# Masking the softmax weights on GpSimd in half of the quads and on TensorE in the other half, with the five instruction lists written anew

## The chip, the core and the metric

The kernel runs on one core of a Trainium2 chip. The core has five engines that work side by side: TensorE (PE, matrix products; its weight loads are shown as PEld), VectorE (DVE), ScalarE (ACT), GpSimd (POOL) and SyncE (SP), which here only issues DMAs. Each engine runs its own list of instructions strictly in order, and the engines wait for one another on semaphores. The metric is the device time of one execution in microseconds (us); lower is better.

## The reference

`x` holds 128 sequences of 128 rows with 128 features, `adj` is one 128 x 128 matrix whose zeros mean "no edge". Two blocks follow one another, each with a residual sum and a layer norm:

```python
x = _layernorm(x + _L0_gnn_ref(x, adj, ...))
x = _layernorm(x + _L1_gnn_ref(x, L1_gnn_W, adj))
```

The first block is two graph convolutions, `relu(adj @ (x @ Wg + bg))` twice, and after them four LSTMs in turn, which run over windows of 1, 2, 3 and 4 rows; the last hidden state of a window replaces its last row. The second block is attention with 4 heads of 32 features, masked by the graph:

```python
qkv = h @ W                                   # q, k, v for 4 heads
mask = jnp.where(adj == 0, -jnp.inf, 0.0)
scores = q @ k.T / np.sqrt(32) + mask
out = softmax(scores) @ v
```

So a softmax weight must be exactly zero wherever `adj` is zero.

## The kernel before

**Tiling.** The 128 sequences are 8 groups of 16; a group is 4 quads of 4 sequences. A quad is one 128 x 512 tile (4 x 128 columns), which fills one of the 8 PSUM banks. float32 values are carried through TensorE as a float16 high part and a low part, so most products are three matmuls (hi x hi, lo x hi, hi x lo). The groups overlap: while one is in its LSTMs, the attention of the one or two groups before it is worked off.

**Pieces.** All work is cut into pieces, and for every engine a table `ORDER` lists its pieces in the order of execution. A word such as `5e12/0` is group 5, piece `e`, quad 1, sequence 2, in PSUM bank 0. On TensorE: `g` graph product (k = 0 to 3), `c` the gates of an LSTM unit (unit A to V; gates 0, 2, 1, 3), `o` turns the hidden state back, `t` turns the normalised rows, `q`, `k`, `v` projections, `s` scores for the row maximum, `h` turns the row maximum, `e` the scores for the exponential, `m` weights times values. Units A to D are the LSTM over windows of one row (512 columns each), E to H of two rows (512), I to N of three rows (336 columns), O to V of four rows (256 columns); from the second row of a window on, a gate takes six matmuls, before that three. Unit V is a group's last. After it come `o` for the last two quads, the residual sum and norm 1, and the group's attention.

**What follows an `e` piece.** ScalarE takes the exponential from PSUM into `prob_t` (L1017). Then the low part of the weights is made (`prob_lo`), and only after that may TensorE's `m` piece (L939 to L941) run. Zero weights where there is no edge come about in one of two ways:

- GpSimd's piece `f` (`prob_kept`, L744 and L747): it multiplies the bits of the exponentials by a 0/1 matrix and then subtracts the high part.
- TensorE's mask: if a (group, quad, sequence) has no `f` piece, `expo` first adds a large negative number to the masked scores (L920), and the low part is a plain subtraction, piece `e` of GpSimd (L735) or of VectorE (L1170).

```python
masked_here = (g, "f", q, b) not in COUNT.get("prob_kept", {})
if masked_here:
    pe.matmul(o, identb[:], mask_t[:, None, :].to_broadcast([P, HEADS, T]),
              start=True, stop=False, skip_group_check=True)
```

Before, all 112 tiles of groups 0 to 6 take piece `f`, and the 16 tiles of group 7 take the mask.

**Norms.** Norm 1 and norm 2 take sums on VectorE (L1144), a chain of small operations on GpSimd (`b` for norm 1, `C` for norm 2; L681 to L700; the last of them, `offset`, is needed only where ScalarE normalises), and the normalising itself: four operations of 128 x 128 per quad, on GpSimd for norm 1 (L727, piece `x`), on ScalarE for norm 2 (L1027, piece `r`). Group 7 has its own short form (`n`, `N`; L709 to L716). Piece `m` on GpSimd adds the attention's result to the residual (L762).

The order in which the program's pieces stand was fixed ahead of time in the table; nothing is decided while it runs.

Of the kernel before, what the change touches and what calls it, by code (L numbers as in the profile page):

```python
# [63 lines left out]
def units_before(u):  # L64
# [8 lines left out]
        0g00/0 0g10/1 0g01/2 0g11/3 0g02/4 0g12/5 0g03/6 0g13/7 0cA0/0 0g20/1 0g30/2 0cA2/3 0g21/4 0cA3/5 0g31/6  # L73
        0g22/7 0g32/1 0g23/2 0cB0/3 0g33/4 0cB2/6 0cB3/0 0cC0/7 1g00/1 1g10/5 0cC2/2 1g01/6 0cC3/4 1g11/3 1g02/1
        0cE0/2 1g12/5 0cE2/6 1g03/0 0cE3/3 0cD0/7 1g13/1 1g20/5 0cD2/6 0cD3/4 1cA0/2 1g30/0 1cA2/1 1g21/6 1cA3/3
        0cG0/5 1g31/7 0cG2/0 1g32/1 0cG1/6 1g22/4 1g33/2 0cG3/7 0cF0/0 2g10/3 0cF2/1 1g23/6 2g11/4 0cF3/5 1cB0/2
        2g12/3 2g00/1 1cB2/0 1cB3/7 1cC0/4 2g13/6 1cC2/3 2g01/1 1cC3/0 0cI0/5 2g30/2 2g02/3 0cI2/6 2g31/1 0cI3/2
        0cH0/7 2g32/4 0cH2/3 2g03/6 0cH1/1 0cH3/5 0cK0/0 2g20/4 0cK2/2 0cK1/3 2g21/6 0cK3/1 0cJ0/7 2g22/4 0cJ2/2
        0cJ3/5 1cE0/3 2g23/6 1cE2/0 1cE3/4 0cM0/2 0cM2/7 0cM1/1 3g00/5 0cM3/0 1cD0/3 1cD2/6 3g01/7 1cD3/5 1cG0/4
        3g02/1 1cG2/6 2g33/2 1cG1/7 1cG3/0 3g10/3 0cO0/1 0cO2/6 0cO3/5 1cF0/2 3g11/7 1cF2/4 1cF3/3 0cL0/6 0cL2/1  # L80
        0cL1/0 0cL3/4 1cI0/2 1cI2/1 3g12/5 1cI3/7 0cQ0/0 0cQ2/6 0cQ1/1 0cQ3/5 0cN0/2 0cN2/6 0cN1/4 0cN3/1 1cK0/7
        1cK2/0 1cK1/3 1cK3/6 0cS0/5 0cS2/4 0cS1/2 0cS3/0 0cP0/1 0cP2/3 0cP3/7 1cH0/4 1cH2/2 1cH1/6 1cH3/5 0cR0/3
        0cR2/1 0cR1/2 0cR3/7 0cU0/0 0cU2/6 0cU1/4 0cU3/1 1cM0/2 1cM2/5 1cM1/3 1cM3/6 1cJ0/4 1cJ2/0 0o1/7 1cJ3/5
        0o0/1 0cT0/3 0cT2/2 0cT1/0 0cT3/7 2cA0/4 2cA2/1 2cA3/2 1cL0/6 3g03/5 1cL2/1 1cL1/0 1cL3/3 2cB0/4 3g20/1
# [1173 lines left out]
```

## Time and profile before

| | |
|---|---|
| median of 3 runs | 866.08 us (865.15 to 867.14) |
| profiled execution, its own time | 864.82 us |
| its span in the trace | 862.9 us |
| busy: TensorE / VectorE / ScalarE / GpSimd | 813.0 / 696.8 / 689.0 / 522.7 us |
| granted TensorE clock, mean | 0.98 of full |

The span is the time from the first to the last instruction in the trace. An instruction's duration on TensorE includes its way through the array, and the next one starts before it ends; what a matmul costs in a row of matmuls is the distance from its start to the start of the next.

### The profile page before, as it was taken

To read this page: it belongs to the slowest core of one execution; us is meant where nothing else is said; L and a number is where in the kernel's file an instruction comes from. 1 tells how busy PE (TensorE), PEld (TensorE's weight loads), DVE (VectorE), ACT (ScalarE), POOL (GpSimd) and SP (SyncE) were. 2 spreads that over 40 slices of the span, in tenths; PEclk is the share of its full clock that TensorE was granted. 3 is DMA by queue.
4 is the path that set the end of the run, shared out by engine and by line. 5 is a ranking of instruction groups with operands and counts; after the bars stand their busy time and mean duration, and the time that the engine had idled before them with its cause. 6 is when DMAs were issued, how large, how long until landed. Compare 5 with 4: busy or idle time off the path is not lost.

```text
span 862.9 us, 20994 instructions
## 1 busy us (share of the span) xinstructions
PE 813.0 (94%) x7744; PEld 603.7 (70%) x7744; DVE 696.8 (81%) x1637; ACT 689.0 (80%) x1449; POOL 522.7 (61%) x986
## 2 busy tenths in 40 slices
PE   7999999999999999999999999999999999987763
PEld 6877677867676777876667786868665676766542
DVE  3766768888888788888898798888897888877885
ACT  3877888788888888889888878788888888776654
POOL 4000002144766459786179568876789779999986
PEclk9999999999999999999999999999999999998986
DMA  8110000323122322214241333322233223340451
GB/s 251 43 42 25 26 1 25 120 85 116 51 73 63 93 71 56 68 56 123 70 123 60 103 87 87 112 75 76 79 95 96 77 76 90 109 123 27 142 155 50
DMA packets 101221, 71.19 MB, mean 82 GB/s; under 512 B 9216, under 2 KB 100224, under 8 KB 101120
## 3 DMA queue, kind: packets, MB, share of 16 engines
q1 hardware_dynamic: 99392, 68.80, 27.4%
q8 instruction: 63, 1.03, 0.5%
q10 hardware_dynamic: 1728, 1.05, 0.4%
q14 instruction: 38, 0.31, 0.1%
HBM read 44.38 MB, written 25.17 MB: 81 GB/s over the span
## 4 chain that ended last, share of the span: by engine, by line
PE 74%; POOL 17%; DVE 4%; DMA 2%; issue 1%; ACT 1%; SPq 1%; ACTq 0%; POOLq 0%; DVEq 0%
PE ps L832 10%; PE ps L834 9%; PE ps L833 9%; PE ps L838 5%; PE ps L837 5%; PE ps L836 5%; POOL prob_t L744 5%; POOL prob_lo L747 4%; PE ps L807 4%; PE ps L811 3%; PE ps L809 3%; PE ps L805 3%; PE ps L897 2%; PE ps L894 2%; PE ps L923 2%; POOL x L762 2%
## 5 line engine op out<-in xcount | busy, mean ns | idle before, releaser
L982 ACT ACTIVATE ps<-ps,bias_half 128x256 f32<-128x256 f32 (+2 forms) x448 | 235.8, 536 | 60.9 <-PE ps L838 40.7
L744 POOL TENSOR_TENSOR prob_t<-prob_t,edge_t 128x512 int32<-128x512 int32 x112 | 142.8, 1275 | 97.2 <-ACT prob_t L1017 97.1
L832 PE MATMUL ps<-state_hi,w_hi 128*128 128x256 f16 (+2 forms) x528 | 162.7, 308 | 4.2 <-DVE run_lo L1124 1.9
L834 PE MATMUL ps<-state_lo,w_hi 128*128 128x256 f16 (+2 forms) x528 | 162.1, 307 | 0.0
L833 PE MATMUL ps<-state_hi,w_lo 128*128 128x256 f16 (+2 forms) x528 | 161.9, 307 | 0.0
L681 POOL TENSOR_TENSOR mean_sum<-stats 128x4 f32<-128x4 f32 x56 | 12.0, 214 | 181.6 <-DVE stats L1144 181.6
L747 POOL TENSOR_TENSOR prob_lo<-prob_t 128x512 f16<-128x512 f32 x112 | 116.6, 1041 | 8.8
L982 ACT ACTIVATE gate_g<-ps,bias 128x512 f32<-128x512 f32 (+2 forms) x176 | 100.4, 571 | 23.1 <-PE ps L838 13.5
L837 PE MATMUL ps<-run_hi,w_lo 128*128 128x256 f16 (+2 forms) x384 | 116.2, 303 | 0.0
L838 PE MATMUL ps<-run_lo,w_hi 128*128 128x256 f16 (+2 forms) x384 | 116.2, 303 | 0.0
L836 PE MATMUL ps<-run_hi,w_hi 128*128 128x256 f16 (+2 forms) x384 | 116.1, 302 | 0.0
L1110 DVE SCALAR_TENSOR_TENSOR ps<-ps,tanh_c 128x512 f32<-128x512 f32 (+2 forms) x176 | 95.4, 545 | 20.1 <-ACT tanh_c L992 19.6
L1189 DVE TENSOR_REDUCE row_max<-ps 128x4 f32<-128x512 f32 x128 | 87.1, 686 | 19.8 <-PE ps L897 19.5
L1017 ACT ACTIVATE prob_t<-ps 128x512 f32<-128x512 f32 x128 | 75.6, 596 | 18.6 <-PE ps L923 18.3
L1089 DVE SCALAR_TENSOR_TENSOR ps<-ps,gate_g 128x256 f32<-128x256 f32 (+2 forms) x128 | 70.0, 547 | 17.2 <-ACT gate_g L982 16.3
L1027 ACT ACTIVATE x<-x,offset,rstd 128x128 f32<-128x128 f32 x144 | 59.3, 487 | 16.2 <-POOL offset L716 11.3
L992 ACT ACTIVATE tanh_c<-cell 128x256 f32<-128x256 f32 (+2 forms) x144 | 69.2, 482 | 1.0 <-DVE cell L1104 0.4
L834 PEld LDWEIGHTS ps<-state_lo,w_hi 128*128 128x128 f16 x528 | 51.5, 98 | 24.4
L832 PEld LDWEIGHTS ps<-state_hi,w_hi 128*128 128x128 f16 x528 | 51.8, 98 | 24.0 <-DVE run_lo L1124 3.4
L1072 DVE TENSOR_TENSOR u<-ps,bg 128x512 f32<-128x512 f32 x64 | 43.9, 687 | 27.9 <-PE ps L809 13.6
L833 PEld LDWEIGHTS ps<-state_hi,w_lo 128*128 128x128 f16 x528 | 51.9, 98 | 14.0
L939 PE MATMUL ps<-value_hi,prob_t 128*128 128x33 f16 x512 | 45.6, 179 | 15.2 <-POOL prob_lo L747 9.0
(118 smaller groups left out, 2272.2 us busy)
## 6 DMA issues: line engine op xcount, KB each, us to landing
x_res<-in_x SPq DMA_DIRECT2D x32, 256.0 KB, 3.1
query_stack<-kept_query_hi SPq DMA_DIRECT2D x64, 128.0 KB, 2.8
key_stack<-kept_key_hi SPq DMA_DIRECT2D x64, 128.0 KB, 2.6
out<-x SPq DMA_DIRECT2D x32, 256.0 KB, 2.7
x_in<-in_x_t SPq DMA_DIRECT2D x29, 256.0 KB, 3.0
kept_query_hi<-query_hi SPq DMA_DIRECT2D x32, 128.0 KB, 1.8
kept_query_lo<-query_lo SPq DMA_DIRECT2D x32, 128.0 KB, 2.5
kept_key_hi<-key_hi SPq DMA_DIRECT2D x32, 128.0 KB, 1.7
```

The source lines that it names most:

```text
L744: pool.tensor_tensor(bits, bits, edge_t[:, None, :].to_broadcast([P, HEADS, T]), ALU.mult).then_inc(S["prob_kept"], 1)
L747: pool.tensor_tensor(prob_lo[:, b, :, :], prob_t[:, b, :, :], prob_hi[:, b, :, :], ALU.subtract).then_inc(S["prob_lo_pool"], 1)
L832: pe.matmul(o, w_hi[:, 0, w, :], in_hi, start=True, stop=False)
L833: pe.matmul(o, w_lo[:, 0, w, :], in_hi, start=False, stop=False)
L834: mm = pe.matmul(o, w_hi[:, 0, w, :], in_lo, start=False, stop=t == 0)
L836: pe.matmul(o, w_hi[:, 1, w, :], own(run_hi, g, u), start=False, stop=False)
L837: pe.matmul(o, w_lo[:, 1, w, :], own(run_hi, g, u), start=False, stop=False)
L838: mm = pe.matmul(o, w_hi[:, 1, w, :], own(run_lo, g, u), start=False, stop=True)
L982: act.activation(dst, gate_bank(g, u, i), ACT.Tanh, bias=bc[:, w:w + 1], scale=scale).then_inc(S["gate_act"], 1)
L1017: act.activation(prob_t[:, b, :, :], bank(g, "e", q, b).rearrange("p (h t) -> p h t", h=HEADS), ACT.Exp, scale=HD ** -0.5).then_inc(S["exp ...
L1110: dve.scalar_tensor_tensor(out=gate_bank(g, u, O_), in0=gate_bank(g, u, O_), scalar=1.0, in1=own(tanh_c, g, u), op0=ALU.add, op1=ALU.mult) ...
L1189: dve.tensor_reduce(row_max[:, q, b:QB * HEADS:QB], bank(g, "s", q, b).rearrange("p (h t) -> p h t", h=HEADS), AX_X, ALU.max).then_inc(S[" ...
```

## The change

Only the table changes. In quads 0 and 2 of groups 0 to 6 nothing changes in kind. In quads 1 and 3 of groups 0 to 6 (56 tiles, 14 quads):

- GpSimd's `f` becomes `e`: L744 goes, the subtraction stays (now L735). TensorE's `e` piece of that tile gets the mask matmul L920.
- Norm 2 is normalised by GpSimd (piece `r` on GpSimd, four L727 per quad) and no longer by ScalarE (four L1027), and the chain `C` becomes `B`, without the last operation `offset` (L700).

All five lists are then written anew: the counts of all other pieces are the same, but their places, and the banks, are not.

```diff
     "POOL": """
-        0b0 0b1 0x0 0x1 0b3 0b2 0x3 0x2 0f00 0f01 0f02 0m00 0f10 1b0 1x0 0f03 1b1 1x1 0f11 0m01 0C0 0f12 1b2 1b3
+        0b0 0b1 0x0 0x1 0b3 0x3 0b2 0x2 0f00 0f01 0f02 1b0 1b1 1x0 0e10 0f03 1x1 0m00 1b2 0e11 1x2 1b3 0m01 0e12
...
```

Two places show what moved. First TensorE, before, around the piece `5e12` (the exponential's scores of group 5, quad 1, sequence 2), which stands among gates of group 7's unit K:

```order
L832 MATMUL ps<-state_hi,w_hi 128x336
L833 MATMUL ps<-state_hi,w_lo 128x336
L834 MATMUL ps<-state_lo,w_hi 128x336
L836 MATMUL ps<-run_hi,w_hi 128x336
L837 MATMUL ps<-run_hi,w_lo 128x336
L838 MATMUL ps<-run_lo,w_hi 128x336
L923 MATMUL ps<-query_stack,key_stack 128x128 x4
```

The same piece in the list after stands among the gates of group 6's unit V:

```order
L832 MATMUL ps<-state_hi,w_hi 128x256
L833 MATMUL ps<-state_hi,w_lo 128x256
L834 MATMUL ps<-state_lo,w_hi 128x256
L836 MATMUL ps<-run_hi,w_hi 128x256
L837 MATMUL ps<-run_hi,w_lo 128x256
L838 MATMUL ps<-run_lo,w_hi 128x256
L920 MATMUL ps<-mask_t,identb 128x512
L923 MATMUL ps<-query_stack,key_stack 128x128 x4
```

It has the mask in front of it now, and more of the other work ahead of it: gates of group 7 (all of units J, L and M and the last of unit K), gates of group 6 (all of units R and T, three of unit V), and `6o0`, `6o1`, `6t0`, `6q0`, `6k0`; only `5s32` went behind it. Second GpSimd, before, from the piece of this same tile on:

```order
L744 TENSOR_TENSOR prob_t<-prob_t,edge_t 128x512
L747 TENSOR_TENSOR prob_lo<-prob_t 128x512
L681 TENSOR_TENSOR mean_sum<-stats 128x4
L682 TENSOR_TENSOR mean_gap<-stats 128x4
L683 TENSOR_TENSOR squares<-stats 128x4
L685 TENSOR_TENSOR minus_mean<-mean_sum,minus_half 128x4
L686 TENSOR_SCALAR squares_eps<-squares 128x4
L687 TENSOR_TENSOR half_gap<-mean_gap,half 128x4
L689 TENSOR_TENSOR gap_square<-half_gap 128x4
L693 TENSOR_TENSOR var_eps<-squares_eps,gap_square 128x4
L696 TENSOR_TENSOR rstd<-var_eps,minus_half 128x4
L700 TENSOR_TENSOR offset<-minus_mean,rstd 128x4
```

And after:

```order
L735 TENSOR_TENSOR prob_lo<-prob_t 128x512
L762 TENSOR_TENSOR x<-mixed,x 128x256 x2
L744 TENSOR_TENSOR prob_t<-prob_t,edge_t 128x512
L747 TENSOR_TENSOR prob_lo<-prob_t 128x512
L681 TENSOR_TENSOR mean_sum<-stats 128x4
```

One operation in place of two for this tile. From here to the end of GpSimd's list, by pieces:

| pieces from this tile's on | f | e | m | C | B and b | x and r | n and N |
|---|---|---|---|---|---|---|---|
| before | 26 | 8 | 22 | 8 | 4 | 4 | 8 |
| after | 12 | 22 | 23 | 4 | 6 | 6 | 8 |

## Rows read from the trace of the kernel before

**Rows 1.** The page: the chain of waits by engine

```profile
PE 74%; POOL 17%; DVE 4%; DMA 2%; issue 1%; ACT 1%; SPq 1%; ACTq 0%; POOLq 0%; DVEq 0%
```

**Rows 2.** Stretches: length, then PE, PEld, DVE, ACT, POOL busy; clock, DMA, GB/s

```profile
0.00:604.00 604.00, 594.85 (x5282) 446.80 (x5283) 489.56 (x1081) 496.57 (x1028) 301.88 (x585) 1.00 0.27 78
604.00:795.00 191.00, 177.35 (x1891) 127.03 (x1890) 158.00 (x409) 153.78 (x338) 165.31 (x302) 0.97 0.30 87
795.00:862.90 67.90, 40.80 (x576) 29.90 (x573) 49.19 (x148) 38.65 (x84) 55.49 (x101) 0.82 0.39 110
```

**Rows 3.** Timeline, TensorE, in us: start, duration, line, operands, shape, count

```profile
705.05 0.38 PE L894 MATMUL ps<-mask,identb 128*128 128x512 bf16 x1
705.27 0.39 PE L897 MATMUL ps<-key_stack,query_stack 96*128 96x128 f16 x4
705.49 0.31 PE L832 MATMUL ps<-state_hi,w_hi 128*128 128x336 f16 x1
...
707.81 0.39 PE L923 MATMUL ps<-query_stack,key_stack 98*128 98x128 f16 x4
...
710.69 0.27 PE L838 MATMUL ps<-run_lo,w_hi 128*128 128x256 f16 x1
710.80 0.22 PE L849 MATMUL ps<-ident,state_hi 128*128 128x128 f16 x1
...
795.07 0.27 PE L838 MATMUL ps<-run_lo,w_hi 128*128 128x256 f16 x1
```

**Rows 4.** Timeline, GpSimd: from 710.78 us on, at 795, its last operation

```profile
710.78 1.30 POOL L744 TENSOR_TENSOR prob_t<-prob_t,edge_t 128x512 int32<-128x512 int32 x1 [1.57 <-ACT prob_t L1017]
...
713.16 0.21 POOL L681 TENSOR_TENSOR mean_sum<-stats 128x4 f32<-128x4 f32 x1
...
716.16 0.20 POOL L681 TENSOR_TENSOR mean_sum<-stats 128x4 f32<-128x4 f32 x1
...
721.62 1.75 POOL L727 TENSOR_SCALAR x<-x,minus_mean,rstd 128x128 f32<-128x128 f32 x4
723.33 1.29 POOL L744 TENSOR_TENSOR prob_t<-prob_t,edge_t 128x512 int32<-128x512 int32 x1
724.70 1.04 POOL L747 TENSOR_TENSOR prob_lo<-prob_t 128x512 f16<-128x512 f32 x1
725.70 1.28 POOL L744 TENSOR_TENSOR prob_t<-prob_t,edge_t 128x512 int32<-128x512 int32 x1
...
794.35 0.20 POOL L709 TENSOR_TENSOR minus_mean<-moments,minus_one 128x4 f32<-128x4 f32 x1
...
796.13 0.72 POOL L762 TENSOR_TENSOR x<-mixed,x 128x256 f32<-128x256 f32 x1
796.81 1.27 POOL L744 TENSOR_TENSOR prob_t<-prob_t,edge_t 128x512 int32<-128x512 int32 x1
...
858.25 0.20 POOL L716 TENSOR_TENSOR offset<-minus_mean,rstd 128x4 f32<-128x4 f32 x1
```

**Rows 5.** Waits of TensorE for GpSimd, 700 to 800 us: total, times, longest

```profile
PE ps L939 <- POOL prob_lo L747: 2.4, 2, 1.4
...
PE ps L858 <- POOL x L727: 2.3, 2, 1.9
PE ps L939 <- POOL prob_lo L747: 2.3, 1, 2.3
```

**Rows 6.** Waits of GpSimd in 800 to 863 us

```profile
POOL prob_lo L735 <- ACT prob_t L1017: 2.0, 2, 1.6
...
POOL minus_mean L709 <- DVE moments L1153: 1.4, 1, 1.4
...
POOL x L762 <- DVE mixed L1222: 1.0, 1, 1.0
```

**Rows 7.** A stretch of ten us near the end; ScalarE's last four operations

```profile
785.00:795.00 10.00, 6.71 (x73) 4.90 (x70) 5.98 (x29) 5.40 (x13) 9.39 (x14) 0.66 0.11 30
...
858.48 1.65 ACT L1027 ACTIVATE x<-x,offset,rstd 128x128 f32<-128x128 f32 x4 [2.95 <-POOL offset L716]
```

More of the change, by code:

```diff
@@ new lines @@
+        0o0/0 2cA0/2 2cA2/3 2cA3/6 1cL0/4 3g03/7 1cL2/0 1cL1/3 1cL3/1 0cT0/2 0cT2/5 0cT1/0 0cT3/3 2cB0/6 2cB2/5
+        2cB3/4 3g20/7 1cO0/0 3g13/2 1cO2/5 0t0/1 1cO3/7 0cV0/3 3g21/5 0cV2/0 0q0/6 0cV1/1 0t1/0 0cV3/4 1cN0/5
+        3g22/1 0k0/7 0v0/3 1cN2/6 1cN1/1 3g30/2 0o3/7 1cN3/4 2cE0/6 0o2/0 2cE2/2 3g31/1 2cE3/7 1cQ0/5 3g32/2
+        1cQ2/1 0s00/6 1cQ1/0 0k1/4 1cQ3/1 2cC0/2 0q1/6 2cC2/3 0s01/7 2cC3/0 1cP0/4 3g23/3 1cP2/6 0t2/5 1cP3/2
+        2cG0/7 0s02/6 2cG2/4 0q2/5 2cG1/6 0s03/1 2cG3/0 2cD0/2 0k2/4 2cD2/3 0s10/6 2cD3/5 1cS0/1 3g33/7 1cS2/4
@@ new lines @@
+        0h0/3 1cS1/6 0s11/2 1cS3/4 1cR0/7 1cR2/5 0s12/6 1cR1/2 0s13/1 1cR3/5 2cF0/0 0v1/2 2cF2/3 0t3/4 2cF3/7
+        1cU0/6 0s20/3 1cU2/1 0s21/2 1cU1/3 0e00/5 1cU3/1 1cT0/4 0k3/2 1cT2/5 0e01/0 1cT1/3 0h1/6 1cT3/5 2cI0/2
+        4g00/6 2cI2/0 0s22/7 2cI3/1 2cH0/6 1o1/0 1o0/3 0e02/2 2cH2/4 0q3/7 2cH1/0 0m00/2 2cH3/3 3cA0/5 0e10/4
+        3cA2/7 0s23/1 3cA3/0 1cV0/2 4g01/4 1cV2/6 0e03/7 1cV1/1 0v2/5 1cV3/7 2cK0/6 1t0/3 2cK2/4 0h2/1 2cK1/2
+        0m01/0 2cK3/1 3cB0/4 4g02/3 3cB2/2 1o2/5 3cB3/6 3cC0/7 1o3/3 3cC2/2 1k0/1 3cC3/5 2cM0/4 0e11/3 2cM2/2
@@ new lines @@
+        3cU3/1 4cF0/3 1e31/7 4cF2/6 5g23/5 4cF3/0 3cT0/4 5g31/2 1v3/7 3cT2/6 3o1/3 3cT1/5 3o0/1 3cT3/6 4cI0/7
+        5g32/2 4cI2/3 1m21/0 4cI3/5 5cA0/1 1e32/4 5cA2/3 1e33/2 5cA3/7 4cH0/0 2q0/4 4cH2/6 2k0/2 4cH1/3 1m30/5
+        4cH3/6 3cV0/4 5g33/1 3cV2/2 1m31/3 3cV1/5 2t1/0 3cV3/7 4cK0/1 2s00/2 4cK2/3 2q1/0 4cK1/5 2k1/6 4cK3/4
+        5cB0/3 2s01/2 5cB2/0 2s02/6 5cB3/5 3o2/7 3o3/0 5cC0/1 5cC2/3 2v0/7 5cC3/2 4cM0/4 6g00/3 4cM2/6 4cM1/1
+        2t2/5 4cM3/6 4cJ0/3 4cJ2/2 4cJ3/1 5cE0/5 2s03/2 5cE2/4 2q2/7 5cE3/3 5cD0/2 2k2/4 5cD2/6 2h0/1 5cD3/5
@@ new lines @@
+        2m31/6 4cV1/4 6g33/1 4cV3/0 5cO0/7 3v1/3 5cO2/6 3s13/4 5cO3/2 3e01/5 5cN0/1 3s20/6 5cN2/5 3s21/7 5cN1/4
+        3t3/0 5cN3/6 3h1/5 6cE0/2 4o2/7 6cE2/5 3e02/4 6cE3/3 3e03/7 3s22/5 3q3/0 3s23/4 5cQ0/2 4o3/5 5cQ2/7
+        7g10/1 5cQ1/4 3k3/0 3v2/7 5cQ3/3 6cC0/6 3h2/4 6cC2/2 7g00/0 3m00/4 6cC3/1 7g01/2 7g11/0 5cS0/6 7g02/3
+        7g12/2 3e10/7 3m01/0 3e11/4 5cS2/3 3e12/1 5cS1/7 3e13/2 5cS3/5 5cP0/4 3s30/3 5cP2/0 3m10/1 5cP3/2 3e20/7
+        3s31/3 3e21/0 3s32/6 3v3/4 6cD0/1 4t0/7 6cD2/3 7g03/0 6cD3/6 3s33/4 4t1/2 4k0/7 6cG0/3 4q0/5 3h3/4
@@ new lines @@
+        4h3/4 6cN1/7 5q1/4 4m20/1 6cN3/6 7cH0/2 4e30/5 4m11/0 5v0/4 4e22/7 7cH2/1 5s02/3 7cH1/5 5s03/0 5t2/7
+        4e23/6 7cH3/1 6cS0/3 5h0/0 6cS2/6 5k2/7 6cS1/5 5q2/0 6cS3/2 7cI0/6 4e31/4 7cI2/7 4m21/0 7cI3/5 6cP0/4
+        5s10/3 6cP2/7 4m30/0 6cP3/6 5v1/3 5e00/7 5t3/4 6cU0/2 5s20/1 6cU2/7 4e32/4 6cU1/6 4e33/1 6cU3/7 6cR0/5
+        5s11/4 6cR2/0 5s12/1 6cR1/6 5s13/2 6cR3/4 7cK0/0 6o0/3 7cK2/7 5e01/6 7cK1/1 5k3/5 7cK3/2 7cJ0/3 5h1/6
+        7cJ2/7 7cJ3/5 5q3/6 5s21/1 6cT0/4 4m31/7 6cT2/0 5v2/3 5e02/1 5s22/7 6cT1/0 6o1/6 6t0/2 5s23/1 6cT3/7
@@ new lines @@
+        7cM0/6 5m00/5 7cM2/2 5e10/1 5e03/2 7cM1/0 6q0/1 7cM3/5 7cL0/2 6k0/4 7cL2/3 5h2/1 7cL1/7 5e11/0 7cL3/3
+        5s30/4 6cV0/6 5s31/0 6cV2/7 5m01/1 6cV1/2 5e12/4 6cV3/7 5m10/5 7cO0/3 5e20/4 7cO2/0 5s32/1 7cO3/5 5v3/2
+        5s33/4 6t1/0 7cN0/1 5e13/6 5e21/3 7cN2/0 6k1/6 6o2/4 5h3/7 6q1/3 7cN1/0 5m11/2 7cN3/5 7cQ0/4 6s00/7
+        7cQ2/6 6s01/2 5e22/3 6s02/0 7cQ1/6 6v0/7 7cQ3/3 6s03/2 5m20/1 6t2/0 5e30/6 5e23/2 6o3/4 5e31/6 6q2/0
+        6h0/6 6k2/5 7cP0/2 7cP2/6 7cP3/4 5m30/0 6s10/6 7cS0/3 5m21/2 7cS2/6 7cS1/5 6e00/4 6s11/6 5e32/2 6s12/4
@@ new lines @@
+        7cS3/1 7cR0/2 6s13/5 7cR2/6 5e33/3 6s20/4 6e01/5 6s21/6 6v1/1 7cR1/3 6h1/5 7cR3/4 7cU0/0 6s22/5 7cU2/3
+        6s23/7 7cU1/2 6m00/6 7cU3/3 6e10/2 6t3/4 7cT0/0 5m31/2 7cT2/5 6e02/1 7cT1/4 6q3/5 7cT3/7 6e03/1 6k3/2
+        7o0/3 7o1/5 6e11/1 6v2/4 6v3/3 6h2/5 6m01/1 6e12/0 6e13/5 7cV0/2 7cV2/4 7cV1/7 7cV3/0 7t0/3 6s30/6
+        6m10/1 7k0/5 6e20/4 6s31/3 6e21/7 7q0/6 6s32/2 7t1/3 6s33/4 7v0/2 6m11/7 6e22/6 6e23/4 7k1/5 7q1/3 6h3/6
+        7v1/2 7o3/0 7o2/5 6m20/4 7s00/3 7s01/0 7s02/5 7s03/6 6e30/3 7t2/2 6m21/0 6e31/7 7s10/5 6e32/6 7q2/3
@@ L309 @@
+        7B0 7K1 7k1 7Q1 7q1 7B1 7b1 7a1 6h3 7A1 7q2 7k2 7Q2 7K2 7h0 7b2 7a2 7A2 7B2 7K3 7k3 7Q3 7q3 6s0 7B3 7b3
+        7a3 7h1 7A3 6s2 7h2 6s1 7h3 7s0 6s3 7s1 7s2 7s3
     """,
```

417 lines of the change are left out of this document (190 added, 227 removed).

## Prediction

> **What bounds the kernel now.** I read the busy times and the chain of waits first [rows 1]. The reader is to see two things: TensorE, busy nearly throughout, takes 74% of the chain, and the rest of it is mostly GpSimd's (17%), although GpSimd has much less to do over the span. So I cut the span in three, to see where either is full [rows 2]. Up to 604 us TensorE is busy 594.85 of 604, and the other engines have nearly a fifth or more to spare: this part costs what TensorE's list costs. From 604 to 795 us, where group 7's last gate ends [rows 3], TensorE is idle 13.65 us, and GpSimd is busy 165.3 of 191. In the last 67.9 us nothing is full, GpSimd (55.5) the most.
>
> The timeline of GpSimd shows the second bound [rows 4]. At 710.78 us it starts tile (5, quad 1, sequence 2) after a wait of 1.57 us for the exponential; from there to its last operation, which ends at 858.45, it waits 4.4 us in all, all of it after 800 [rows 6]. So from 710.78 on the kernel ends when GpSimd's list ends, 147.7 us later, and then come 4.45 us for ScalarE's last four operations and the store [rows 7], 862.9 in all. Its start is set by TensorE, which reaches that tile's `e` piece at 707.81 [rows 3]. I call this tile the hand-over.
>
> **The change part by part.** All sums are made against the profiled execution (span 862.9, own time 864.82); the median shown, 866.08, lies 1.26 above it, and I add that at the end.
>
> *The mask on TensorE.* The trace has this matmul in another place: the mask of the scores, L894, also 512 columns of bf16. It starts at 705.05 and the next matmul at 705.27 [rows 3], so it costs 0.216 us in a row of matmuls, not its duration of 0.38. 56 of them are 12.1 us. In the first 604 us no idle time is there that could hide them.
>
> *GpSimd.* From start to start [rows 4]: L744 with L747 takes 2.37 us (723.33 to 725.70), L747 alone 1.00 (724.70 to 725.70), and L735 is the same subtraction, so 1.37 goes per tile: 56 x 1.37 = 76.7 us less. Four L727 take 1.71 (721.62 to 723.33): 14 quads are 24 us more. The chain with `offset` takes 3.00 (713.16 to 716.16), without it 2.73 (two of them from 716.16 to 721.62). GpSimd is relieved by some 56 us in all, but relief counts only where it is the bound.
>
> *ScalarE* loses 14 x 1.65 = 23 us [rows 7]. I give it nothing: up to 604 us it is busy 82% beside a full TensorE [rows 2]. At worst some of it is worth a fraction of a microsecond per group; if ScalarE's cover went the other way there is nothing to lose, as it only gets less.
>
> *The order.* The hand-over is later on TensorE's list. A matmul of 512 columns costs 0.216 us, one of 256 0.109 (710.69 to 710.80), so one of 336 0.142, and one of 128 0.055 (four L897 from 705.27 to 705.49) [rows 3]. New ahead of the hand-over are gates with 63 matmuls of 336 columns = 9.0 us and 66 of 256 columns = 7.2, 16 turning matmuls of 128 columns in `6o0` and `6o1` = 0.9, six of 512 columns in `6q0` and `6k0` = 1.3, and four of float32 in `6t0`, for which I take twice the price of float16, 0.4: 18.8. `5s32` goes behind it: 0.216 + 4 x 0.055 = 0.44. Of the 56 masks 42 stand ahead of it, and its own: 43 x 0.216 = 9.3. Together 27.7 us later.
>
> What GpSimd has left from there shrinks. The counts are in the table beside the order, the prices above, and an `m` is 0.68 (796.13 to 796.81), an `n` or `N` 1.78 (794.35 to 796.13) [rows 4]. Before: 26 x 2.37 + 8 x 1.00 + 22 x 0.68 + 8 x 3.00 + 4 x 2.73 + 4 x 1.71 + 8 x 1.78 = 140.5, to which the trace adds 7.2 (4.4 of waits, 2.8 of stretched operations and small gaps). After: 12 x 2.37 + 22 x 1.00 + 23 x 0.68 + 4 x 3.00 + 6 x 2.73 + 6 x 1.71 + 8 x 1.78 = 118.9. So 21.6 less.
>
> The sum is +27.7 - 21.6 = +6.1 us: the hand-over at 738.5, GpSimd's end at 738.5 + 118.9 + 7.2 = 864.6, the span 869.0, the profiled time 870.9, the median **872**. The other clock agrees: group 7's last gate ends at 795.3 before [rows 3]; it has 52 of the masks ahead of it (11.2 us) while 4.0 us of group 6's attention (four `s`, four unmasked `e`, two `m`, one `h`) has gone behind it, so it moves by +7.2 if TensorE idles as before; what follows it then has about 5 us more of TensorE work, in a stretch where TensorE is idle 27 of 68 us [rows 2].
>
> The waits that the new lists bring or take are in no row of before. I bound them. From below: TensorE idles 13.65 us from 604 to 795 [rows 2], and three rows name GpSimd for 7.0 of it [rows 5]; if half of the idle time (6.8) went from ahead of the hand-over, and all of GpSimd's 7.2 behind it, 14 us would come back. From above: the 12.1 us of masks in full and as much waiting as now, +12, and a few more where a list in a new order waits in a new place. I take the waits as before, since the new lists are as full on TensorE as the old.
>
> **The clock.** TensorE's granted clock is 1.00 up to 604 us, 0.97 to 795, and 0.82 after that; it falls where TensorE idles, 0.66 in the ten us with 6.71 busy [rows 2, 7]. Half clock (1.2 GHz) held for 0.03 x 191 / 0.5 = 11 us and then 0.18 x 67.9 / 0.5 = 24 us, of which at most the busy part costs. The Trainium skill (TensorE: Matmul & The Clock Gate, part 1) says the same the other way round: the default state is throttled and activity releases it. By that rule more matmuls in the thin end would keep the clock up, and the change would get back part of its masks; by the sum above it gets none.
>
> **The rivals.**
>
> *Faster: GpSimd's relief is worth more than the masks.* Place: 604 to 795 us, and GpSimd's list after the hand-over. For it: GpSimd is in 17% of the chain, and TensorE waits for it by name [rows 1, 5]. Price: 10 of the 14 us above: 869.0 - 10 = 859.0, a median of 862. It decides from 6 us of recovered waits on. Against it: the hand-over is 27.7 us later, and GpSimd's 118.9 us behind it are there whatever waits go; even with none the end is 738.5 + 118.9 + 4.45 = 861.9, so it needs an earlier hand-over too. 0.20.
>
> *The clock stays up.* Half of the masks' price comes back through matmuls at 2.4 instead of 1.2 GHz in the end: +0 to +1, median 866 to 867. For it the clock row at 785 us [rows 7]; against it, TensorE's pace is not what sets the end there. 0.06. With half of the relief instead, the same time: another 0.07.
>
> *Slower by the full price.* TensorE's list is the bound all along and the end is as long as before: +12.1, median 878. For it the 594.85 of 604 [rows 2]; 0.22.
>
> *New waits.* Quads 1 and 3 of group 6 are normalised by GpSimd near the very end (four L727 ahead of the last residual sums), and the lists put much of group 5 later, so that the end carries more: +18, median 884. 0.07.
>
> *That the change doesn't do what it says* is out: the list after has 56 L920 more and 56 L744 fewer.
>
> **How the numbers follow.** Forecast 872 us, 0.38; its own range 868 to 876. A measurement of this kernel tells about 0.2%, 1.7 us, from no change. Faster 0.20; within 0.2% 0.06 + 0.07 = 0.13; slower 0.38 + 0.22 + 0.07 = 0.67. For 8 in 10 the range takes in the rival of the full price and most of the fast one: 861 to 880.
>
> **What would show it.** The mask L920 in 72 instances with 0.216 us to the next start; TensorE without idle time up to 600 us and every group's end later by 1.7 us per group; the hand-over piece at 735 to 736 us on TensorE, GpSimd without long waits behind it and its last operation near 864; group 7's last gate at 802. Wrong would be: a hand-over before 732, or GpSimd with gaps of over 10 us in the last 120 us (then something else sets the end), or TensorE's idle time from 604 us on shrunk by more than 10 us.

## The result and the profile after

The changed kernel takes 870.32 us in the median of 20 runs (866.12 to 872.94), the kernel before 866.74 in 20 runs (863.00 to 870.35). The ratio is 1.0037, with a 95% interval of 1.0020 to 1.0053: slower by 3.2 us, between 1.7 and 4.6. The forecast was +6.1, and 872 us. The profiled execution is a rather slow one of its kind, 872.62 us with a span of 870.8; that of before was 864.82 with 862.9. Differences of the two traces are therefore larger than those of the medians, and I use them for where time goes, and the ratios for how much. Below, a ratio is turned into microseconds with 866.7.

The page after, busy time and the chain by engine (as [rows 1]):

```profile
PE 820.7 (94%) x7800; PEld 611.0 (70%) x7800; DVE 701.2 (81%) x1637; ACT 670.5 (77%) x1393; POOL 474.5 (54%) x972
PE 81%; DMA 6%; POOL 4%; DVE 3%; SPq 3%; issue 1%; ACT 1%; ACTq 0%; POOLq 0%; DVEq 0%
```

GpSimd's share of the chain has gone from 17% to 4%, TensorE's has grown from 74% to 81%, and DMAs have 6%. The same three stretches as [rows 2], with the second border where the forecast had put the last gate:

```profile
0.00:604.00 604.00, 593.60 (x5232) 446.04 (x5233) 486.51 (x1070) 483.42 (x995) 266.33 (x567) 1.00 0.25 74
604.00:802.00 198.00, 187.93 (x2028) 136.28 (x2027) 170.42 (x426) 157.64 (x338) 154.76 (x304) 0.99 0.33 99
802.00:870.80 68.80, 39.20 (x544) 28.70 (x542) 44.30 (x143) 29.40 (x61) 53.38 (x102) 0.73 0.36 98
```

Up to 604 us TensorE is as full as before. The clock at the end is 0.73, no higher than before, and TensorE is no busier in that stretch (39.2 of 68.8 us, against 40.8 of 67.9). The Trainium skill's rule (TensorE: Matmul & The Clock Gate, part 1), that activity releases the throttle, is not at odds with that.

Two places of TensorE's timeline answer to [rows 3], the hand-over with its mask, and the last matmul of group 7's last gate:

```profile
731.71 0.38 PE L920 MATMUL ps<-mask_t,identb 128*128 128x512 bf16 x1
731.92 0.39 PE L923 MATMUL ps<-query_stack,key_stack 98*128 98x128 f16 x4
...
791.15 0.27 PE L838 MATMUL ps<-run_lo,w_hi 128*128 128x256 f16 x1
```

The mask costs 0.21 us to the next start, as priced. The hand-over's `e` scores start at 731.92; the forecast was 735.5. The last gate ends at 791.4, where the forecast was 802: not 7 us later than before but 4 us earlier. GpSimd's timeline (as [rows 4]), at the hand-over and at the end:

```profile
733.02 1.04 POOL L735 TENSOR_TENSOR prob_lo<-prob_t 128x512 f16<-128x512 f32 x1 [0.45 <-ACT prob_t L1017]
...
852.48 1.04 POOL L735 TENSOR_TENSOR prob_lo<-prob_t 128x512 f16<-128x512 f32 x1
...
855.65 2.24 POOL L727 TENSOR_SCALAR x<-x,minus_mean,rstd 128x128 f32<-128x128 f32 x4
857.86 0.73 POOL L762 TENSOR_TENSOR x<-mixed,x 128x256 f32<-128x256 f32 x1
858.54 1.04 POOL L735 TENSOR_TENSOR prob_lo<-prob_t 128x512 f16<-128x512 f32 x1
...
866.14 0.20 POOL L716 TENSOR_TENSOR offset<-minus_mean,rstd 128x4 f32<-128x4 f32 x1
```

From 733.02 to 866.34 are 133.3 us, for a list priced at 118.9. Its waits from 733.5 us on (engine, line, what it waited for, total, times, longest):

```profile
POOL prob_lo L735 <- ACT prob_t L1017: 3.3, 4, 1.8
POOL x L762 <- DVE mixed L1222: 3.1, 2, 1.8
POOL prob_t L744 <- ACT prob_t L1017: 2.1, 1, 2.1
POOL minus_mean L709 <- DVE moments L1153: 1.3, 1, 1.3
POOL mean_sum L681 <- DVE stats L1144: 0.8, 2, 0.5
```

They sum to 10.6 us, where 4.4 stood behind the hand-over before [rows 6]. In the last 120 us of its trace GpSimd is busy 99.7:

```profile
750.80:870.80 120.00, 82.41 (x1081) 62.26 (x1080) 86.01 (x258) 65.91 (x143) 99.67 (x186) 0.83 0.33 94
```

At 855.65, in the rows above, the reader sees the normalisation of group 6's quad 3 standing ahead of the last residual sums: the four operations take 2.2 us there.

### The profile page after: what moved, and what is told of

It is laid out like the page before. It is cut to its first block, busy times and chain, and to the rows that moved or that the text cites. A ratio compares the mean times of both kernels' runs of the same rounds, so it can differ in the third digit from the quotient of the medians.

```text
span 870.8 us, 21028 instructions
## 1 busy us (share of the span) xinstructions
PE 820.7 (94%) x7800; PEld 611.0 (70%) x7800; DVE 701.2 (81%) x1637; ACT 670.5 (77%) x1393; POOL 474.5 (54%) x972
## 4 chain that ended last, share of the span: by engine, by line
PE 81%; DMA 6%; POOL 4%; DVE 3%; SPq 3%; issue 1%; ACT 1%; ACTq 0%; POOLq 0%; DVEq 0%
PE ps L832 10%; PE ps L834 10%; PE ps L833 10%; PE ps L836 6%; PE ps L837 6%; PE ps L838 6%; PE ps L807 3%; PE ps L811 3%; PE ps L809 3%; PE ps L805 3%; PE ps L894 3%; PE ps L897 3%; PE ps L923 3%; DMA key_stack<-kept_key_lo 2%; SPq L631 2%; PE ps L782 2%
## 5 line engine op out<-in xcount | busy, mean ns | idle before, releaser
L744 POOL TENSOR_TENSOR prob_t<-prob_t,edge_t 128x512 int32<-128x512 int32 x56 | 71.5, 1276 | 97.8 <-ACT prob_t L1017 97.6
L838 PE MATMUL ps<-run_lo,w_hi 128*128 128x256 f16 (+2 forms) x384 | 115.8, 301 | 0.0
L1110 DVE SCALAR_TENSOR_TENSOR ps<-ps,tanh_c 128x512 f32<-128x512 f32 (+2 forms) x176 | 94.8, 544 | 19.3 <-ACT tanh_c L992 18.7
L1089 DVE SCALAR_TENSOR_TENSOR ps<-ps,gate_g 128x512 f32<-128x512 f32 (+2 forms) x128 | 69.9, 546 | 15.0 <-ACT gate_g L982 13.3
L735 POOL TENSOR_TENSOR prob_lo<-prob_t 128x512 f16<-128x512 f32 x64 | 66.6, 1042 | 22.5 <-ACT prob_t L1017 22.3
L727 POOL TENSOR_SCALAR x<-x,minus_mean,rstd 128x128 f32<-128x128 f32 x168 | 73.9, 457 | 1.6
L762 POOL TENSOR_TENSOR x<-mixed,x 128x256 f32<-128x256 f32 x64 | 47.2, 742 | 43.5 <-DVE mixed L1222 43.3
```

Of the source, the lines that this page charges most:

```text
L727: ins = pool.tensor_scalar(x1[:, g % 2, r, :], x1[:, g % 2, r, :], minus_mean[:, i, r:r + 1], rstd[:, i, r:r + 1], ALU.add, ALU.mult)
L744: pool.tensor_tensor(bits, bits, edge_t[:, None, :].to_broadcast([P, HEADS, T]), ALU.mult).then_inc(S["prob_kept"], 1)
L838: mm = pe.matmul(o, w_hi[:, 1, w, :], own(run_lo, g, u), start=False, stop=True)
L1110: dve.scalar_tensor_tensor(out=gate_bank(g, u, O_), in0=gate_bank(g, u, O_), scalar=1.0, in1=own(tanh_c, g, u), op0=ALU.add, op1=ALU.mult) ...
```

## The experiments

Every ratio is to the kernel before, timed in the same rounds, with its 95% interval.

**Places in the traces.** A place late in a trace can't be compared between kernels as it stands, because the traces differ already in their first 120 us. I count from a common point: the 32nd of the 384 matmuls L838 (the last matmul of a gate that takes six), which comes before any piece that an edit below touches. The 288th starts near the 604 us that end the first stretch of [rows 2], the 384th is that of the last gate. For the kernel before and for the one with the masks alone these are:

```profile
118.80 0.31 PE L838 MATMUL ps<-run_lo,w_hi 128*128 128x336 f16 x1
605.45 0.27 PE L838 MATMUL ps<-run_lo,w_hi 128*128 128x256 f16 x1
```

```profile
117.99 0.31 PE L838 MATMUL ps<-run_lo,w_hi 128*128 128x336 f16 x1
610.69 0.27 PE L838 MATMUL ps<-run_lo,w_hi 128*128 128x256 f16 x1
801.02 0.27 PE L838 MATMUL ps<-run_lo,w_hi 128*128 128x256 f16 x1
```

Read in the same way from all traces (us between the starts; the last column runs to the end of the span):

| kernel | 32nd to 288th | 288th to 384th | 384th to the end |
|---|---|---|---|
| before | 486.7 | 189.6 | 67.8 |
| masks alone | 492.7 | 190.3 | 69.3 |
| relief alone | 484.3 | 182.0 | 68.6 |
| masks and relief | 492.1 | 183.6 | 68.8 |
| whole change, old order | 495.0 | 185.9 | 69.4 |
| norm on GpSimd alone | 490.4 | 198.0 | 72.5 |
| masks in group 6 | 486.5 | 187.9 | 67.2 |
| masks in groups 5 and 6 | 486.5 | 188.9 | 67.3 |
| masks in odd quads of 3 to 6 | 487.6 | 184.0 | 67.8 |
| changed kernel | 479.8 | 190.2 | 79.6 |
| changed, without its masks | 473.2 | 189.9 | 77.8 |
| changed, all norms on ScalarE | 484.0 | 195.9 | 76.5 |
| changed, group 6's norms on ScalarE | 480.0 | 189.2 | 76.3 |
| the same, no masks in groups 0 to 2 | 485.1 | 189.7 | 77.3 |

Each row is one trace. Three kernels have the same work and lists in the first stretch (before, masks in group 6, masks in groups 5 and 6), and agree there within 0.2 us. The last five rows have another order, so they are to be compared among themselves.

**The mask's price alone.** The lists of before; TensorE's mask is added in quads 1 and 3 of groups 0 to 6, and GpSimd still zeroes there.

```diff
-masked_here = (g, "f", q, b) not in COUNT.get("prob_kept", {})
+masked_here = (g, "f", q, b) not in COUNT.get("prob_kept", {}) or (g < 7 and q % 2 == 1)
```

> The lists of before, and only the price: TensorE adds its mask in quads 1 and 3 of groups 0 to 6 (56 matmuls L920 more), while GpSimd still does its own zeroing there. Theory of the prediction: 0.216 us each, none hidden; about 42 of them stand ahead of the hand-over to GpSimd, so +9 to +12 us (ratio 1.010 to 1.014). Rival that idle time of TensorE hides a good part: below +5 us. Rival that a mask costs its whole duration of 0.38: +21 us.

Measured: 1.0067 (1.0041 to 1.0094), +5.8 us, or 3.6 to 8.1. Half of the price of 12.1 us in the middle, just above the rival's bound of 5. The table shows which masks hide. The first stretch, where TensorE is full, holds 32 of them (6.9 us) and is 6.0 us longer than before: nearly the full price. The second holds 20 (4.3 us) and is 0.7 longer. So it is the late masks that hide. The hand-over's scores start here:

```profile
714.31 0.39 PE L923 MATMUL ps<-query_stack,key_stack 98*128 98x128 f16 x4
```

6.5 us after 707.81 before [rows 3], 7.3 counted from the 32nd L838, for 43 masks priced at 9.3.

**The relief alone.** The lists of before; in those quads `f` becomes `e` on GpSimd and no mask is added.

```diff
 POOL (and so in every odd quad of groups 0 to 6)
-0f10
+0e10
-masked_here = (g, "f", q, b) not in COUNT.get("prob_kept", {})
+masked_here = g == 7
```

> The lists of before, and only the relief: GpSimd leaves out the multiplication L744 in quads 1 and 3 of groups 0 to 6, and no mask stands in for it (the zero weights of those quads are left out). Theory of the prediction: GpSimd's list after the hand-over at 708 us is shorter by 14 x 1.37 = 19 us, of which the end gets back what no other engine holds: -8 to -12 us (0.986 to 0.991). Rival that GpSimd only seems the bound: 0 to -2 us. Nothing before 700 us should move in either.

Measured: 0.9861 (0.9832 to 0.9891), -12.0 us, at the upper end of the forecast. The last gate's last matmul:

```profile
787.23 0.30 PE L838 MATMUL ps<-run_lo,w_hi 128*128 128x256 f16 x1
```

It starts 7.8 us earlier than at 795.07 before [rows 3], 10.0 counted from the 32nd L838, so most of the gain comes ahead of the last gate. "Nothing before 700 us should move" fell: the first stretch of the table is 2.4 us shorter, and the hand-over's scores come 4.3 earlier (705.69, counted from 121.00). The end behind the gate takes as long as before (68.3 against 67.6 us), although GpSimd has less to do in it.

**Mask and relief together, old order.** `f` becomes `e` in the odd quads, with the mask that follows from it.

> The first half of the change in the lists of before: in quads 1 and 3 of groups 0 to 6 TensorE masks and GpSimd only subtracts; norms as before. Theory of the prediction: the two terms add, +9 to +12 and -8 to -12, so within 3 us of before (0.997 to 1.003). Rival that only TensorE's list counts: +12 (1.014). Rival that the relief counts for more than the end can give: -5 (0.994).

Measured: 0.9972 (0.9956 to 0.9989), -2.4 us, *faster* than before. Against the relief alone the masks cost 9.6 us here: more than the 5.8 above, since GpSimd no longer covers them, and in the middle still less than 12.1 (the intervals of the two runs don't exclude it). The sum came out as the theory had it. In the table the masks on top of the relief cost 7.8 us in the first stretch, for 6.9, and 1.6 in the second, for 4.3.

**The whole change, old order.** The same, and norm 2 of the odd quads goes to GpSimd, three pieces behind its chain.

```diff
 POOL (and so for each odd quad of groups 0 to 6)
-0f13 0m11 0C1 0f21 0f22 0f23 0m20
+0e13 0m11 0B1 0f21 0f22 0f23 0r1 0m20
 ACT
-3iF 0r1 2cN3
+3iF 2cN3
```

> The whole change without the new order: as the kernel with the mask in the old lists, and GpSimd also normalises norm 2 of quads 1 and 3 of groups 0 to 6, each three pieces behind its chain, in place of ScalarE. Theory of the prediction: four or more of the normalisations (1.71 us each) come after the hand-over and lengthen GpSimd's list by 7 us, so +2 to +7 us over the mask in the old lists (1.004 to 1.008 over before): then the new order is worth nothing or a little. Rival that the new order made it slower: at or below before (1.000). Rival that the old lists fit the new work badly: over 1.012.

Measured: 1.0074 (1.0046 to 1.0103), +6.4 us. The norm on GpSimd costs 8.8 us over the kernel without it. It is slower than the changed kernel by 3.2 us: the intervals (1.0046 to 1.0103, and 1.0020 to 1.0053) overlap a little, so the new order gave back something like 3 us, or nothing. Its last gate's last matmul starts later than the changed kernel's 791.15:

```profile
800.29 0.42 PE L838 MATMUL ps<-run_lo,w_hi 128*128 128x256 f16 x1
```

**The norm on GpSimd alone.** As above, but all zeroing stays on GpSimd and no mask is added.

> The second half of the change alone, in the lists of before: GpSimd keeps all its zeroing and also normalises norm 2 of quads 1 and 3 of groups 0 to 6, in place of ScalarE. With the masks in, this half cost some 8 us. Theory A, the operations lengthen GpSimd's list where it is the bound, from 708 us on: the four of them behind the hand-over cost 4 x 1.71 = 7 us, and some ahead of it add waits: +7 to +12 us over before (1.008 to 1.014), more than with the masks in, since GpSimd has less room here. Theory B, that half costs only through some clash with the new masks: 0 to +2 us.

Measured: 1.0177 (1.0148 to 1.0206), +15.3 us: theory A's direction, and more than its 7 to 12. Waits of TensorE between 450 and 805 us in this kernel, first, and in the kernel before:

```profile
PE ps L939 <- POOL prob_lo L747: 7.0, 5, 3.0
PE ps L923 <- DMA query_stack<-shift_t: 4.4, 1, 4.4
PE ps L832 <- DVE value_lo L1183: 2.5, 2, 2.3
```

```profile
PE ps L939 <- POOL prob_lo L747: 5.8, 4, 2.3
PE ps L858 <- POOL x L727: 2.3, 2, 1.9
```

So the waits that name GpSimd did not grow (7.0 us in the rows, against 8.1 before). The wait of 4.4 us for a DMA is new, and which chain of waits carries the rest stays open. The same view of the kernel with the masks and without the norm on GpSimd has no wait for GpSimd among its first seven; its longest is another:

```profile
PE ps L832 <- DVE run_lo L1124: 3.5, 3, 2.4
```

The hand-over comes 7.1 us later than before, 8.2 counted from the 32nd L838, with the very same list on TensorE:

```profile
714.90 0.39 PE L923 MATMUL ps<-query_stack,key_stack 98*128 98x128 f16 x4
```

So 14 x 1.71 = 24 us on GpSimd cost 15.3 us where GpSimd is nearly full and 8.8 behind the masks. Theory A put most of it behind the hand-over; of the 12.1 us that this trace has lost at the last gate, 8.2 are lost ahead of the hand-over.

**The changed kernel without its masks.**

```diff
-masked_here = (g, "f", q, b) not in COUNT.get("prob_kept", {})
+masked_here = g == 7
```

> The changed kernel with the 56 masks of quads 1 and 3 left out (their zero weights are left out), all else as it is. In the old lists the masks cost 5.8 us where GpSimd still zeroed as well, and 9.7 (from -12.1 to -2.4) where it did not. Theory of the prediction: in the new lists 43 of them stand ahead of the hand-over, so at least 9 and up to 12 us less than the changed kernel: 0.990 to 0.993 of before. Rival, that the end of the new lists is set by latencies that do not shift with TensorE: under 6 us less (0.997 or more).

Measured: 0.9937 (0.9915 to 0.9959); 8.7 us under the changed kernel. Between the two answers, nearer the theory: the masks cost 72% of 12.1 us in the new lists. The table shows the same split as in the old order: 6.6 us in the first stretch for 30 masks (6.5 us), 0.3 in the second for 22 (4.8 us).

**The norms back on ScalarE, new order.** All 14 quads:

```diff
 POOL
-3f22 3B1 3f23 3r1 3m21
+3f22 3C1 3f23 3m21
 ACT
-5nR 6nF
+5nR 3r1 6nF
```

> The changed kernel with its order kept, but norm 2 of quads 1 and 3 goes back to ScalarE (each set into ScalarE's list at the point that ScalarE had reached in the profile of the changed kernel when the chain on GpSimd ended). Theory A: the change's loss is that half, so this gains 6 to 9 us over the changed kernel and is 2 to 6 us under before (0.993 to 0.998). Theory C, that the new order itself makes the end longer (what follows group 7's last gate took 79.4 us in place of 67.6): at most 3 us are gained, and it stays at 1.000 or above.

Measured: 1.0098 (1.0065 to 1.0132), +8.5 us: *slower* than the changed kernel by 5.3. Theory A fell for the new order. The last gate's last matmul starts here:

```profile
801.78 0.27 PE L838 MATMUL ps<-run_lo,w_hi 128*128 128x256 f16 x1
```

That is 10.6 us after the changed kernel's 791.15, with the same order on TensorE, VectorE and SyncE. In the diff the normalisation stands between two steps of the LSTMs (`n` is the tanh of a cell), which TensorE's next gates wait for. Whether ScalarE's relief is worth this much, or only my places for it are bad, this run can't tell.

**Only group 6's two norms back on ScalarE.**

```diff
 POOL
-7e10 6B1 6r1 7m01 7e12 7e20 6B3 7m10
+7e10 6C1 7m01 7e12 7e20 6C3 7m10
-7N0 6r3 7m30
+7N0 7m30
 ACT
-7e13 7e20 7e21 7e22 7e23 7e30
+7e13 6r1 7e20 7e21 7e22 7e23 6r3 7e30
```

> The changed kernel, with norm 2 of only group 6's quads 1 and 3 back on ScalarE (behind 7e13 and ahead of 7e30). In the profile of the changed kernel GpSimd is without a long gap from 853 us to its end at 866.3, and the four operations of quad 3 take 2.2 us of that. Theory A: -2 to -4 us against the changed kernel (about 0.999 to 1.001 of before). Theory C: no gain, as the last scores' transfers and row maxima set the end and not GpSimd; within 1 us of the changed kernel (1.003 to 1.005).

Measured: 1.0015 (0.9993 to 1.0036). The middle is 1.9 us under the changed kernel; the intervals overlap, so it is likely but not shown. In its profile nothing moves up to the last gate (790.39 against 791.15), and what follows takes 3.4 us less. Stretches up to the last gate and behind it, first this kernel, then the changed one:

```profile
790.70:866.70 76.00, 47.32 (x661) 34.30 (x659) 51.61 (x157) 41.39 (x88) 60.33 (x108) 0.78 0.36 102
```

```profile
791.40:870.80 79.40, 48.05 (x662) 34.86 (x660) 52.79 (x157) 38.30 (x80) 63.59 (x116) 0.77 0.35 98
```

**Masks only where GpSimd is full, old order.** Three kernels, all with norm 2 on ScalarE and the lists of before: the 16 tiles of group 6; the 32 tiles of groups 5 and 6; the 32 tiles of quads 1 and 3 in groups 3 to 6.

```diff
 POOL
-6f00 ... 6f33          (group 6; groups 5 and 6; odd quads of 3 to 6)
+6e00 ... 6e33
```

> The lists of before, norms as before; only the 16 tiles of group 6, which are all behind the hand-over, go to TensorE's mask. TensorE gets 16 x 0.216 = 3.5 us more, all of it where it idles; GpSimd gets 22 us less, all of it where it is the bound. Prediction's theory: nothing moves before 750 us, and -8 to -12 us at the end (0.986 to 0.991), as much as the relief without masks gave (-12.1). Rival, that relief counts also ahead of the hand-over: -3 to -6 us (0.993 to 0.997).

Measured: 0.9958 (0.9942 to 0.9974), -3.6 us. The forecast of -8 to -12 fell. All of that relief (22 us of GpSimd's work) is behind the hand-over, and it was to be the part that counts one for one. GpSimd waits instead, 22.7 us in all behind the hand-over where 4.4 stood before [rows 6]. The two longest sums, from ScalarE's exponentials and VectorE's sums for the norms:

```profile
POOL prob_lo L735 <- ACT prob_t L1017: 10.9, 7, 4.6
POOL mean_sum L681 <- DVE stats L1144: 4.6, 2, 3.4
```

Nothing that stands ahead of the hand-over was changed, and yet its scores start at

```profile
710.79 0.39 PE L923 MATMUL ps<-query_stack,key_stack 98*128 98x128 f16 x4
```

3.0 us after 707.81: so much do two profiled executions differ on their own. 2.0 of that are there already at the 32nd L838 (120.85 against 118.80), and the other 1.0 comes up behind 605 us. Places in single traces are to be read with that in mind.

> The lists and norms of before; masks on TensorE in all 32 tiles of groups 5 and 6, none elsewhere. Group 6 alone gave -3.6 us, less than the -8 to -12 that I had expected, so some of the relief must be worth something ahead of the hand-over at 708 us. If so, the 16 tiles of group 5 (16 x 1.37 = 22 us on GpSimd between 650 and 750) bring it to -6 to -9 us (0.990 to 0.993). If relief behind and ahead is worn off by the masks' own price, it stays at -3 to -4 (0.996).

Measured: 0.9930 (0.9901 to 0.9960), -6.1 us, just inside the -6 to -9. It doesn't show what I wanted it to, though: ten of group 5's 16 tiles stand behind the hand-over as well, and the interval overlaps that of group 6 alone.

> The lists and norms of before; masks on TensorE only in quads 1 and 3 of groups 3 to 6 (32 tiles), where GpSimd is busy; in groups 0 to 2 GpSimd, which has long waits there, zeroes as before. If a mask ahead of 604 us is paid in full and the relief there is worth nothing, this is 24 x 0.216 = 5 us under the mask in all odd quads: -6 to -8 us against before (0.991 to 0.993). Rival, that early masks hide in idle time: as that kernel, -2 to -3 us (0.997).

Measured: 0.9943 (0.9924 to 0.9961), -4.9 us, 2.5 under the mask in all odd quads, where a full price gives 5. The intervals overlap a little, so the ratios make it only probable that the early masks are paid. The traces are clearer: the first stretch of the table is 4.5 us shorter than with the mask in all odd quads, for 24 masks priced at 5.2, and the second is as long (184.0 and 183.6). So the early masks are paid at most of their price, and the relief that goes with them gives little back.

**The same thought in the new order.** The kernel with group 6's norms on ScalarE, and no masks in groups 0 to 2.

```diff
 POOL (and so in the odd quads of groups 0 to 2)
-0e10
+0f10
```

> The lists of the changed kernel, with two edits: group 6's last norms on ScalarE as in the run before (which took 2.2 us off), and no masks in groups 0 to 2 (GpSimd zeroes there, 24 tiles). If early masks are paid in full and GpSimd has room there: 5 us under the run before, 0.995 to 0.997 of before. If GpSimd's room in the new lists is gone because it normalises too: no gain, 1.000 to 1.003.

Measured: 1.0062 (1.0040 to 1.0083): 4 us *slower* than with the masks, although 24 matmuls are gone. Waits of TensorE from 200 to 604 us, this kernel first, then the one with the masks:

```profile
PE ps L939 <- POOL prob_lo L747: 5.8, 4, 2.6
PE ps L849 <- DVE state_lo L1124: 1.7, 1, 1.7
PE ps L894 <- DMA key_stack<-kept_key_lo: 1.1, 1, 1.1
```

```profile
PE ps L894 <- DMA key_stack<-kept_key_lo: 2.6, 1, 2.6
PE ps L894 <- DMA query_stack<-kept_query_lo: 0.4, 1, 0.4
```

The new lists place TensorE's `m` so close behind GpSimd's piece that the 1.37 us more per tile do not fit, although GpSimd is idle there for long stretches elsewhere. In the table the first stretch, which lost the 24 matmuls, is 5.1 us longer.

## Why the forecast was right, and where its sizes were off

**The direction and the terms were right.** Masks cost (+5.8 alone, 9.6 and 8.7 where GpSimd is relieved), relief gains (-12.0), and GpSimd's new normalising costs (+8.8 behind masks). In the old order these are the steps of one chain to the measured +6.4: -12.0, then the masks to -2.4, then the norm. They do not simply add: run alone, the masks cost 5.8 and the norm 15.3. The forecast of +6.1 is nearer the change in the old order than in the new one (+3.2), by accident, since it priced the new lists; the measured interval (1.7 to 4.6) does not reach it.

**The masks' term was right in the first 605 us and too large behind them.** I had priced each at 0.216 us on the way to the hand-over, 9.3 us, on the ground that TensorE is busy 594.85 of the first 604 us [rows 2]. There the price holds, in three pairs of traces that differ only by the masks: 6.0, 7.8 and 6.6 us for 6.9, 6.9 and 6.5. From there to the last gate the same pairs show 0.7, 1.6 and 0.3 us for 4.3, 4.3 and 4.8. I had charged the full price there too, and that is the part that was mis-sized. The room is larger than the 13.65 us of idle time that I read for that stretch. A matmul's shown duration is longer than its distance to the next start (0.27 against 0.109 in [rows 3]), so short waits between matmuls are inside the busy time. The loss can be counted another way: each matmul of TensorE's list is priced with the median distance to the next start of its kind (0.216, 0.142 and 0.109 as in the prediction, 0.055 or 0.056 for 128 columns, 0.112 for each float32 pass, of which a graph product has eight, 0.025 for each matmul of an `m` piece, 0.16 for an `h`). Up to the last gate that is 751.5 us before and 758.9 after (7.4 more, near the 7.2 of the forecast); it took 795.3 and 791.4. So 43.8 us were lost in the one and 32.5 in the other, of which the busy time showed 22.8 and 18.7 as idle. Of the 43.8, 24.1 are lost between 605.45 us and the last gate; that is what the late masks hide in.

**That GpSimd's list behind the hand-over sets the end one for one is the step that failed.** Forecast and trace, term by term: the hand-over's scores at 735.5, measured 731.92 (-3.6); GpSimd's start behind them 3.0 us later, measured 1.1 (-1.9); GpSimd's list behind it 126.1, measured 133.3 (+7.2); the rest 4.45, measured 4.46. The sum is +1.7, which but for rounding is the 870.8 against 869.0. That the trace comes so near is luck: the forecast put GpSimd's start there 5.5 us too late and made its list behind it 7.2 too short, and the two errors nearly cancel. The priced work of 118.9 is an addition of rows, and the 7.2 us left for waits became 14.4. The list is a lower bound of the end and not its cause: taking 22 us out of it, with 3.5 us of masks, gave 3.6 us, and GpSimd's waits behind the hand-over grew to 22.7 us. What takes over at once is the way from the last gate to the end, which is 67 to 72 us in all eight variants of the old order, and 67.6 before, whether GpSimd is busy 44.4 us in it (masks in group 6), 55.2 (before) or 58.2 (the norm alone, the longest). What sets its length is not shown.

**Of the prediction's own signs of being wrong** one came, and barely: the hand-over before 732 (its scores at 731.92). GpSimd's waits in the last 120 us add up to 9.9 us by name, just under the 10 that were named; with small gaps it is idle 15.9 us up to its end, where before had 10.9. TensorE's idle time from 604 us on did not shrink by 10: 40.7 before, 39.7 after.

**The last gate was put 11 us too late.** It was to move by +7.2 "if TensorE idles as before", and moved by -3.9. The step that failed is "if TensorE idles as before": the list grew by 7.4 us and the time lost in it shrank by 11.3. Here the faster rival's mechanism is real: relief of GpSimd lets TensorE go on (7.8 us at the last gate in the run with relief alone, 10.0 counted from the 32nd L838), and the new order brings it forward (9.1 us, from 800.29 to 791.15, between the whole change in the old order and in the new).

**What came back at the end.** The gain did not stay. From the last gate to the end before took 67.6 us and after 79.4, 11.8 more; the forecast had put that part at about as long as before. These lines are the stretches before and, for comparison, of the whole change in the old order:

```profile
795.30:862.90 67.60, 40.50 (x573) 29.61 (x571) 49.09 (x148) 38.48 (x83) 55.19 (x101) 0.82 0.39 111
```

```profile
800.70:869.70 69.00, 42.11 (x577) 30.93 (x575) 48.10 (x147) 35.40 (x75) 53.33 (x103) 0.82 0.37 108
```

The eight old-order variants have an end of 67 to 72 us; the four new-order ones have 76 to 78, and the changed kernel 79.4. GpSimd is busy 63.6 us in it after (55.2 before), TensorE 48.1 (40.5). The new order brings the last gate 9 us forward: 4.0 us because more of group 6's attention stands behind it, the rest because TensorE loses less time ahead of it. It pays that back with 10 us of longer end. That the pay-back is work of both engines is seen in these rows; which of them sets it was only partly tried: 3.4 us of it went with the two norms. And it brings the gate forward only with the norm on GpSimd: with all norms on ScalarE the last gate comes at 801.78 in the new order and at 795.60 in the old (masks and relief).

**ScalarE at nothing** was not tested by itself: every run that takes the normalising off ScalarE puts it on GpSimd in the same step. In the old order the two together only cost time (15.3 us without masks, 8.8 with them). In the new order giving it back to ScalarE cost 5.3 us, at the places tried, so there ScalarE's relief may be worth something. This stays open.

**The rivals.** Faster: the waits did come back, 11.3 us of lost time up to the last gate, but the end is 11.8 us longer. The clock did not stay up (0.77 behind the last gate, 0.82 before). The full price did not come: the change cost 1.7 to 4.6 us and not 12.1, and in the middle no run shows 12 us for the masks (5.8, 9.6 and 8.7). "New waits at the end" had the right place (the norm of group 6 on GpSimd is worth some 2 us, likely), and the wrong size.

The best of the runs that compute the whole result is the kernel with the old lists and TensorE's mask in all of groups 5 and 6: 0.9930 of before, -6.1 us, faster than either kernel. Masks in the odd quads of groups 3 to 6 (0.9943) can't be told from it.

## What to carry to other kernels

When work is moved off an engine that is full only in one stretch, move it there only: masks in the last two groups gave -6.1 us, in half the tiles of all groups -2.4, and together with new work for the relieved engine +6.4. Don't spend the relief on the engine in the same change without a run of each half, and price added matmuls stretch by stretch: where TensorE was full they cost 0.9 to 1.1 of their distance from start to start, behind that 0.1 to 0.4. To see how full TensorE is, count starts, not durations. An order written out in lists can bring one landmark forward and lengthen what follows by as much, so compare both parts, and count places in a trace from a point that both kernels share.

## What I had not expected of the hardware

- Matmuls overlap so far in the trace that TensorE's busy time shows about half of what it loses: 22.8 us idle up to the last gate, where 43.8 are lost by the distances from start to start. Where it is full (594.85 of 604 us) it took in next to none of the new matmuls; from there to the last gate, busy 177.35 of 191 us, it took in six tenths and more.
- Taking 24 matmuls away made a kernel 4 us slower (1.0062 against 1.0015), because the work that replaced them sat 1.37 us at a time between two engines that wait for one another.
- Executions of one kernel here spread over 0.8% (863.00 to 870.35 us in 20 runs of before), and a place 708 us into the trace moved by 3.0 us with nothing changed ahead of it, 2.0 of them in the first 120 us.
